# A patch tokenizer and scan front: the order of the second pair's chunks and folds on TensorE, and who makes the low parts and casts

### What does this kernel compute?

```python
main = proj(x, W_main, b_main)                 # 16x16 patches, 768 inputs, 64 channels
xl = proj(_shift2d(x, 0, -SHIFT), W_sx, b_sx)  # four shifted projections of 16 channels
xr = proj(_shift2d(x, 0, SHIFT), W_sx, b_sx)
yu = proj(_shift2d(x, -SHIFT, 0), W_sy, b_sy)
yd = proj(_shift2d(x, SHIFT, 0), W_sy, b_sy)
tok = jnp.concatenate([main, xl, xr, yu, yd], axis=-1)
h = (tok - mu) * jax.lax.rsqrt(var + EPS) * ln_g + ln_b
...
x = _layernorm(h)                              # input of both directions
xc = silu(conv(x @ in_w.T) + conv_b)           # 4 taps, 256 channels
dbc = xc @ xproj_w.T                           # 8 ranks, 16 B and 16 C rows
dt = jax.nn.softplus(dbc[..., :r] @ dt_w.T + dt_b)
h = exp(dt * A) * h + (dt * xc) * B            # along the tokens
y = sum over states of h * C
```

### What does the change do?

On TensorE the second pair's neighbour rounds and the folds stand at other places; `out_w`'s fold is cut in two and comes before the convolution; the step sizes of half 1 come first and wait for the ranks alone, half 0 waits for the residual. Low parts of the second pair: four of six are made by VectorE, two by GpSimd, after the first pair's tokens. ScalarE makes high parts in another order, loads the softplus table in place of the logarithm's after the convolution's SiLU, and copies the selector and the flipped input between the SiLU table load and the SiLU. The casts of B and C (`bc`, `part2`) go from ScalarE to VectorE. The loads of `out_w` and `w2` are issued earlier, those of the second direction's taps, `zw` and `w1` later. Cut to its core:

```diff
-    def silus(act, conv=None, gated=None):
+    def silus(act, conv=None, gated=None, between=None, last=LOG_EXP):
         act.preload_act_table_set(SILU)
+        if between:
+            between()
...
-        act.preload_act_table_set(LOG_EXP)
+        act.preload_act_table_set(last)
...
         block = ctx.enter_context(nc.Block())
         small = [(S.center[:], I.center), (S.cols[:], I.cols), (S.mean[:], I.mean)]
-        late = [(S.xpw[:], I.xproj), (S.dtw[96:96 + R], I.dt_w), (sel, I.sel), (S.ident[:], I.ident),
-                (S.zw[:], I.in_w_z), (S.w1[:], I.ffn_w1)]
+        late = [(S.xpw[:], I.xproj), (S.dtw[96:96 + R], I.dt_w), (sel, I.sel), (S.ident[:], I.ident)]
         def half_of(x):
             return slice(x * HALF * D, (x + 1) * HALF * D)
...
             sp.dma_start(taps[:, 0], I.taps[:, 0]).then_inc(taps_in[0], 16)
             for x in range(HALF):
                 pixels(1, x)
-            sp.dma_start(taps[:, 1], I.taps[:, 1]).then_inc(taps_in[1], 16)
+            for dst, src in ((out_w, I.out_w), (w2, I.ffn_w2)):
+                sp.dma_start(dst, src).then_inc(fold_in, 16)
             for dst, src in late:
                 sp.dma_start(dst, src).then_inc(late_in, 16)
-            for dst, src in ((out_w, I.out_w), (w2, I.ffn_w2)):
-                sp.dma_start(dst, src).then_inc(fold_in, 16)
+            sp.dma_start(taps[:, 1], I.taps[:, 1]).then_inc(taps_in[1], 16)
+            for dst, src in ((S.zw[:], I.in_w_z), (S.w1[:], I.ffn_w1)):
+                sp.dma_start(dst, src).then_inc(last_in, 16)
             M.spread_first_b(sp)
         @block.tensor
         def _(pe):
-            def chunk(n, c):
+            def chunk(n, c, rounds):
                 pe.wait_ge(s.high.sem, s.high.at(n, c + 1))
                 pe.wait_ge(s.low.sem, s.low.at(n, c + 1))
...
                 for j, (w, pixels) in enumerate(((wh, ph), (wh, pl), (wl, ph))):
                     mm = nc.tensor.matmul(tok_ps[:, n, 0:TP], w[:, c * D:(c + 1) * D], pixels[:, n, c],
                                           start=(c == 0 and j == 0), stop=False, skip_group_check=True)
-                for r in ROUNDS_AT.get(c, ()):
-                    if n == 0 and r == 0:
-                        pe.wait_ge(w_in[2], 16)
-                    mm = around(S, tok_ps[:, n, 0:TP], pix[:, n], r, last=(r == len(AROUND) - 1))
+                for r in rounds:
+                    mm = neighbours(n, r)
                 mm.then_inc(s.tok.sem, 1)
+            def neighbours(n, r):
+                if n == 0 and r == 0:
+                    pe.wait_ge(w_in[2], 16)
+                return around(S, tok_ps[:, n, 0:TP], pix[:, n], r, last=(r == len(AROUND) - 1))
+            def fold_out_project(d):
+                for half in range(2):
+                    at = slice((2 * d + half) * D, (2 * d + half + 1) * D)
+                    mm = nc.tensor.matmul(fold_out[:, at], out_w[:, d, half * D:(half + 1) * D], S.center[:],
+                                          start=True, stop=True)
+                return mm
+            def step_size(half):
+                bank = M.B if half else M.A
+                nc.tensor.matmul(bank[:, 0:T], S.dtw[96:96 + R, 0, half * D:(half + 1) * D], M.ranks[96:96 + R],
+                                 start=True, stop=True).then_inc(M.s.dtp.sem, 1)
             for c in range(CH):
-                chunk(0, c)
+                chunk(0, c, ROUNDS_AT.get(c, ()))
             pe.wait_ge(small_in, 16 * len(small))
             pe.wait_ge(s.raw.sem, s.raw.at(0))
             nc.tensor.matmul(cen[:, 0:TP], S.center[:], nrm[:, 0:TP], start=True, stop=True).then_inc(s.mid.sem, 1)
             nc.tensor.matmul(fold_w2[:, 0:1], S.center[:], col(S, "ffn_b2"), start=True, stop=True)\
                 .then_inc(bias_pe, 1)
-            chunk(1, 0)
+            chunk(1, 0, ())
+            pe.wait_ge(pix_part[1][1], 16)
+            neighbours(1, 0)
             pe.wait_ge(s.sq.sem, s.sq.at(0))
             nc.tensor.matmul(var[:, 0:TP], S.mean[:], sq[:, 0:TP], start=True, stop=True).then_inc(s.var.sem, 1)
-            chunk(1, 1)
-            chunk(1, 2)
+            chunk(1, 1, ())
+            chunk(1, 2, (1,))
             pe.wait_ge(s.h.sem, s.h.at(0))
             pe.wait_ge(cls_in, 1)
             nc.tensor.matmul(cen[:, 0:T], S.center[:], S.h[:, 0:T], start=True, stop=True).then_inc(s.cen.sem, 1)
+            pe.wait_ge(fold_in, 32)
+            fold_out_project(0)
             pe.wait_ge(s.sq2.sem, s.sq2.at(0))
             nc.tensor.matmul(var[:, 0:T], S.mean[:], sq, start=True, stop=True).then_inc(s.var2.sem, 1)
-            chunk(1, 3)
+            fold_out_project(1).then_inc(folded_pe, 1)
+            chunk(1, 3, ())
             pe.wait_ge(convw_in, 1)
             pe.wait_ge(s.x.sem, s.x.at(0))
             for half in range(2):
                 M.conv(pe, 0, 0, half, range(TAPS))
-            chunk(1, 4)
+            chunk(1, 4, ())
             pe.wait_ge(late_in, 16 * len(late))
             M.project_pe(pe, 0, 0, 7)
-            pe.wait_ge(fold_in, 32)
+            neighbours(1, 2)
+            pe.wait_ge(M.s.dtr.sem, 1)
+            step_size(1)
+            pe.wait_ge(M.s.res1.sem, 1)
+            step_size(0)
             pe.wait_ge(bias_in, 1)
-            for d in range(2):
-                for half in range(2):
-                    at = slice((2 * d + half) * D, (2 * d + half + 1) * D)
-                    mm = nc.tensor.matmul(fold_out[:, at], out_w[:, d, half * D:(half + 1) * D], S.center[:],
-                                          start=True, stop=True)
-            mm.then_inc(folded_pe, 1)
-            M.project_pe(pe, 0, 0, 9)
-            chunk(1, 5)
             for k in range(FF):
                 mm = nc.tensor.matmul(fold_w2[:, k * D:(k + 1) * D], w2[:, k * D:(k + 1) * D], S.center[:],
                                       start=True, stop=True)
             mm.then_inc(folded_pe, 1)
+            chunk(1, 5, (3,))
+            pe.wait_ge(last_in, 32)
         @block.scalar
         def _(act):
...
             nc.scalar.activation(nrm[:, 0:TP], tok_ps[:, 0, 0:TP], ACT.Identity, bias=col(S, "tok_bias"))\
                 .then_inc(s.raw.sem, 1)
             high(1, 0)
+            high(1, 1)
             square(TP, s.mid, s.sq)
-            high(1, 1)
+            for c in (2, 3):
+                high(1, c)
             inverse_root(TP, s.var, s.log, s.rec)
-            for c in (2, 3):
+            for c in (4, 5):
                 high(1, c)
             for d in range(2):
                 a = COLS[f"a_log{d}"][0]
                 nc.scalar.activation(S.neg_a[:, d], S.cols[:, a:a + 2 * NS].rearrange("p (h s) -> p h s", h=2),
                                      ACT.Exp).then_inc(a_exp, 1)
             square(T, s.cen, s.sq2)
-            high(1, 4)
             inverse_root(T, s.var2, s.log2, s.rec2)
-            high(1, 5)
-            M.silus(act, (0, 0))
+            def beside_conv():
+                act.wait_ge(late_in, 16 * len(late))
+                nc.scalar.activation(S.sel[:], sel, ACT.Copy)
+                act.wait_ge(flip_cleared, 1)
+                M.flip(act, 0)
+            M.silus(act, (0, 0), between=beside_conv, last=SOFTPLUS)
             act.wait_ge(M.s.xp.sem, 1)
             nc.scalar.activation(M.ranks[96:96 + R + NS], M.A[96:96 + R + NS, 0:T], ACT.Copy).then_inc(M.s.dtr.sem, 1)
-            nc.scalar.activation(M.bc[:, 0], M.A[0:96, 0:T], ACT.Copy).then_inc(M.s.bc1.sem, 1)
-            act.preload_act_table_set(SOFTPLUS)
-            M.project_act(act, 0, 0, 9)
-            M.softplus(act, 0, 0, 0)
-            M.softplus(act, 0, 0, 1)
+            for i, half in enumerate((1, 0)):
+                act.wait_ge(M.s.dtp.sem, i + 1)
+                bank = M.B if half else M.A
+                nc.scalar.activation(S.dt[:, 0, half], bank[:, 0:T], ACT.Softplus, bias=col(S, "dt_b0", half))\
+                    .then_inc(M.s.dx.sem, 1)
             act.preload_act_table_set(LOG_EXP)
             act.wait_ge(s.tok.sem, s.tok.at(1))
             nc.scalar.activation(images(S.h[:, T:2 * T])[:, :, 1:L], images(tok_ps[:, 1, 0:TP]), ACT.Identity,
                                  bias=col(S, "tok_bias")).then_inc(s.raw.sem, 1)
-            act.wait_ge(late_in, 16 * len(late))
-            nc.scalar.activation(S.sel[:], sel, ACT.Copy)
-            act.wait_ge(flip_cleared, 1)
-            M.flip(act, 0)
         @block.gpsimd
         def _(pool):
...
                 mul.then_inc(convw_in, 1)
             conv_weights(0)
-            for c in range(CH):
+            pool.wait_ge(s.h.sem, s.h.at(0))
+            for c in (4, 5):
+                pool.wait_ge(s.low.sem, s.low.at(1, c))
                 pool.wait_ge(s.high.sem, s.high.at(1, c + 1))
                 nc.gpsimd.tensor_tensor(pl[:, 1, c], pix[:, 1, c], ph[:, 1, c], ALU.subtract).then_inc(s.low.sem, 1)
             conv_weights(1)
...
```

(27 more changed lines are left out.)

### What did one profiled run look like?

One profiled execution on the slowest core, in us unless ns is written; L12 is line 12 of the kernel. 1 busy time (PEld: TensorE's weight loads), 2 busy tenths in 40 slices (PEclk: granted clock), 3 DMA queues, 4 the chain that ended last, 5 costly groups with the idle time before them and its releaser, 6 DMA issues. The chain is left out here.

```text
span 578.2 us, 6531 instructions; the slowest of 8 cores (572.2 to 578.2 us)
## 1 busy us (share of the span) xinstructions
PE 508.6 (88%) x1992; PEld 293.2 (51%) x1992; DVE 435.9 (75%) x516; ACT 386.7 (67%) x664; POOL 328.9 (57%) x225
## 2 busy tenths in 40 slices
PE   5795989998999989988999889899698899899845
PEld 3352545554454444544445445444356567676643
DVE  3235899988899999999999999999984325544413
ACT  3355786687579868777787867788366657655404
POOL 0425589568978895979996797999621010000002
PEclk9786999999999999999999999999999899999988
DMA  8508215205232400500600500420009700000031
GB/s 259 151 3 218 89 33 194 84 1 170 65 140 63 164 1 12 215 0 3 224 1 1 208 18 2 170 73 1 0 3 313 266 0 1 1 1 0 1 111 56
DMA packets 14272, 47.93 MB, mean 83 GB/s; under 512 B 1734, under 2 KB 5771, under 8 KB 13726
## 3 DMA queue, kind: packets, MB, share of 16 engines
q1 hardware_dynamic: 13102, 46.73, 24.3%
q10 hardware_dynamic: 1136, 0.79, 0.5%
HBM read 45.46 MB, written 2.06 MB: 82 GB/s over the span
## 5 line engine op out<-in xcount | busy, mean ns | idle before, releaser
L1728 POOL TENSOR_TENSOR mb_rings<-scan 128x788 f32<-128x788 f32 x127 | 228.5, 1822 | 26.6 <-DVE mb_rings L1823 19.9
L1823 DVE TENSOR_TENSOR_SCAN mb_rings<-mb_ps,mb_rings 128x788 f32<-128x788 f32 x106 | 189.8, 1790 | 12.3 <-ACT mb_ps L1553 6.8
L1374 PE MATMUL mb_ps<-mb_rings,ident 128*128 128x394 f32 x512 | 192.5, 498 | 2.9 <-DVE mb_zs L1842 2.9
L1553 ACT ACTIVATE mb_ps<-scan,neg_a 128x394 f32<-128x394 f32 x212 | 116.9, 584 | 59.6 <-DVE mb_rings L1823 57.2
L1834 DVE TENSOR_TENSOR mb_rings<-mb_rings,mb_ps 128x788 f32<-128x788 f32 x128 | 121.4, 948 | 4.4 <-PE mb_ps L1365 3.2
L1374 PEld LDWEIGHTS mb_ps<-mb_rings,ident 128*128 128x128 f32 x512 | 95.1, 192 | 56.2 <-issue 14.3
L1365 PE MATMUL mb_ps<-mb_bc,sel 96*128 96x394 bf16 x128 | 43.1, 337 | 30.7 <-DVE mb_rings L1834 29.2
L1170 ACT ACTIVATE mb_rings<-mb_ps,cols 128x394 f32<-128x394 f32 x64 | 36.3, 591 | 34.9 <-PE mb_ps L1121 34.8
L1823 DVE TENSOR_TENSOR_SCAN mb_rings<-scan,mb_rings 128x788 f32<-128x788 f32 x22 | 53.3, 2422 | 0.5 <-POOL mb_rings L1728 0.5
L1154 PE MATMUL mb_conv_ps<-mb_rings,mw 128*128 128x394 f32 x128 | 51.5, 499 | 0.0
L1365 PEld LDWEIGHTS mb_ps<-mb_bc,sel 96*128 96x128 bf16 x128 | 12.3, 96 | 75.8 <-DVE mb_rings L1834 61.9
(11 more groups left out here) (272 smaller groups left out, 787.4 us busy)
## 6 DMA issues: line engine op xcount, KB each, us to landing
scan<-b_rows SPq DMA_DIRECT2D x31, 788.0 KB, 7.5
scan<-in_modes_w SPq DMA_DIRECT2D x4, 2048.0 KB
tk_pix<-in_pixels SPq DMA_DIRECT2D x6, 392.0 KB, 7.6
late_pix<-in_pixels SPq DMA_DIRECT2D x2, 1176.0 KB, 8.5
mw<-in_moe_w SPq DMA_DIRECT2D x2, 1024.0 KB
tk_taps<-in_taps SPq DMA_DIRECT2D x2, 512.0 KB, 9.4
out<-fi_res SPq DMA_DIRECT2D x4, 197.0 KB, 2.7
scan<-b_rows SPq DMA_DIRECT2D x1, 591.0 KB, 8.0
```

Of the source, the lines that this page charges most:

```text
L1374: mm = nc.tensor.matmul(y_ps[:, half, 0:T], S.ident[:], hc[:, k % RING, half], start=(k == 0), stop=(k == NS - 1))
L1553: return nc.scalar.activation(out, dt[:, d, half], ACT.Exp, scale=S.neg_a[:, d, half, k:k + 1])
L1728: nc.gpsimd.tensor_tensor(db[:, k % RING], dtx[:, d], bs[:, k].unsqueeze(1).to_broadcast([P, 2, T]), ALU.mult).then_inc(s.db.sem, 1)
L1823: nc.vector.tensor_tensor_scan(hst[:, k % RING].rearrange("q h t -> q (h t)"), decays.place(S, (n, d, k)), db[:, k % RING].rearrange("q h ...
```

### What were the times without the change?

| | before |
|---|---|
| time, median of 3 | 582.48 us (582.13 to 584.5) |
| profiled execution, its own time | 580.07 us |
| span of the slowest core (core 2) | 578.2 us |
| spans of the 8 cores | 576.7, 573.8, 578.2, 575.9, 577.5, 574.9, 572.2, 576.3 us |
| mean granted clock of the 8 cores | 0.978, 0.984, 0.968, 0.978, 0.983, 0.981, 0.983, 0.971 |
| busy on core 2: TensorE, VectorE, ScalarE, GpSimd | 508.6, 435.9, 386.7, 328.9 us |
| VectorE busy from 80 to 230 us, from 230 to 395 us (core 2) | 139.5 us, 162.2 us |
| the front's last instruction on core 2 (VectorE, L910) starts | 49.94 us |

### What was expected?

TensorE was taken to decide before the first scan step, VectorE from the second scan on. 1.8 us from the ranks, 1 to 2 from the slowest core's late start, 1 to 2 from the clock: 4.7 off 582.5, 577.8 us, range 574.8 to 580.8.

### What happened to the run time?

New time over old: 0.9957, so close to no change.

| | before | after |
|---|---|---|
| time, median of 22 runs each | 583.62 us | 581.07 us |
| ratio, 95% interval | | 0.9957, 0.9942 to 0.9971 (2.5 us less) |
| profiled execution, its own time | 580.07 us | 581.19 us |
| span of the slowest core | 578.2 us | 579.2 us |
| granted clock 1.00 in all of 23 to 32 us | 2 of 8 cores | 8 of 8 cores |

The profiled execution after has a longer span than the one before although its scans come earlier: behind them the part that TensorE bounds took 1.9 us longer on the mean of the cores, in stretches where its clock was granted less (0.87 and 0.88 from 420 to 460 us on cores 0 and 6, for 0.96 and 1.00 before). Two single executions do not show whether the change has a share in that.

A forecast was written before the change was run, and what follows sets the result against it.

The forecast's parts named there:

- The B rows set the start of the scans: Before the second scan: GpSimd's first product waits for the B rows until 51.0 us, and these move only with the ranks.
- Both rounds leave their places: 1.4 to 1.8 us once: TensorE's front: centring matmuls and convolution no longer wait behind neighbour rounds, about 1.4 to 1.8 us once.
- Low parts by VectorE let the second pair's chunks follow without a gap: TensorE's front: with low parts made by VectorE, the second pair's chunks follow without a gap; no size of its own.
- 1.8 us from the ranks: First term of the sum: 1.8 us; core 4 was to gain about that much without the clock.
- 1 to 2 from the slowest core's late start: Second term of the sum: 1 to 2 us more; slowest core 2 was to gain up to 3.8 us.
- 1 to 2 from the clock: Third term: 1 to 2 us; denser TensorE order keeping the clock up on most cores takes 2 to 3 us from the chain.
- From there VectorE is nearly always busy, so a shift should reach the end: From the second scan (54.76 us on core 2) on: VectorE nearly always busy, so an earlier start should reach the kernel's end.

### Why was the prediction wrong: the shift did not reach the end, and the terms of the sum overlapped?

Forecast were 577.8 us, 4.7 us less than before, in a range of 574.8 to 580.8; measured were 581.07 us and a ratio of 0.9957 (0.9942 to 0.9971), 2.5 us less. The direction was right, the size was not.

**The main cause.** The first pair's chain in the front became shorter. From its first centring matmul to the copy of the ranks (the eight rows from which the step sizes are made, copied together with the B rows) it took 18.05 us on all eight cores, where before it took 19.5 to 24.0 us, 21.5 on the mean. This gain of 3.5 us has two parts. The two cores that had TensorE's full clock from 23 to 32 us already before needed 19.5 us, so 1.5 us are the new order's. The other six, which ran the same program in the same execution and were granted 0.50 to 0.81 of the clock in that stretch, needed 21.0 to 24.0 us: the clock accounts for the other 2.0 us of the mean. After the change all eight were granted 1.00. The clock was not switched by itself, so this split rests on the comparison of the cores. In the profiled execution the chain began 1.1 us later than before, in work whose order the change leaves alone, and the ranks were copied at 36.7 to 37.9 us in place of 37.5 to 42.2.

The kernel's time is that of its slowest core, so the late cores count: the last second scan moved from 54.8 to 51.3 us. By the fifth scan only 2.1 us of this 3.5 us was left, and by the 111th 2.4 us. The times give 2.5 us.

The Trainium skill, "TensorE: Matmul & The Clock Gate", section "Part 1: The HAM clock gate", says that the engine's clock is gated to half unless recent activity releases it. The traces agree in part. On core 2 the granted clock fell to 0.50 at the end of an idle stretch of TensorE from 21.2 to 23.1 us, and with that gap filled it stayed at 1.00 on all cores. But cores 1 and 6 kept 1.00 through the same gap, and on core 7 the clock had fallen by 21 us, before the gap.

**The B rows set the start of the scans: right.** It was said that the front's end would come 4 to 5 us earlier, with some 2 us of it behind the ranks, but that the second scan would move only with the ranks. The end came 4.7 us earlier on the mean (47.2 to 42.5 us), 2.4 us of it behind the ranks. The second scan stood 11.5 to 12.1 us behind the ranks, on the mean of the cores, in all seven kernels traced. With the casts and step sizes behind the ranks put back, the front ended 1.7 us later behind them, and the kernel was at 0.9962 of before, the changed kernel's time within the interval.

**"Both rounds leave their places: 1.4 to 1.8 us once", without the clock: right in size, by luck.** At the full clock the chain gained 1.5 us, but not from the places of the rounds. The 1.44 us of a round had been read from a core at half clock; at the full clock it took 0.82. In the kernel before with only the rounds moved, the four cores at the full clock needed 20.5 us from the first centring matmul to the ranks, 1.0 us more than with the rounds in their old places, and the kernel gained nothing (582.57 and 583.07 us beside 582.6). With all low parts of the second pair back on GpSimd in the changed kernel the chain took 19.1 us on seven of eight cores, so the low parts on VectorE are worth 1.1 us of it.

**"Low parts by VectorE let the second pair's chunks follow without a gap": not the reason.** With the low parts back on GpSimd the gap of 1.9 us near 22 us did not come back, and with the rounds moved alone TensorE still idled 2.1 to 2.3 us there for a low part. It closes by something else in the change, most likely the earlier high parts.

**The sum: overlapping terms.** "1.8 us from the ranks, 1 to 2 from the slowest core's late start, 1 to 2 from the clock" counts the clock twice. The slowest core was late because its clock was low: core 2, granted 0.50, needed 23.1 us for the chain, though it had begun it 0.8 us earlier than the mean. What the terms had to add up to, the move of the last second scan, was 3.5 us and not 4.7. The clock's term alone measured 2.0 us on the mean of the cores and 4.4 on the core that lost most (23.95 us for 19.53).

**"From there VectorE is nearly always busy, so a shift should reach the end": this is the step that failed.** From the ranks to the 111th scan the changed kernel needs 335.6 us where the kernel before needed 334.3, on the mean of the cores. Two things took the 1.3 us. The pixels of the third pair are loaded behind the B rows, and ScalarE, which issues in order, waited for them for 3.05 to 4.74 us on every core, against 0.16 to 3.39 before. The fifth scan stood 23.1 us behind the ranks, before 21.8; by the sixth 0.6 us of this loss was left. And a later scan that reads both inputs from SBUF now started behind GpSimd's product in place of ahead of it, on all eight cores: it took 3.06 to 3.35 us, where seven of eight had 1.96 to 1.98 before, and the 14th scan stood 1.6 us further behind the ranks than before. Between the 49th and the 65th scan 0.35 us came back.

With ScalarE's and GpSimd's splits of those pixels into high and low parts placed two scan steps later the wait was gone, the stretch to the 111th scan was 334.3 us, and the kernel took 0.9936 of before (0.9913 to 0.996). With the same shift in the kernel before, that stretch was 335.1 us and the ratio 0.9982. So with the wait removed the traces show the whole gain of the ranks arriving at the 111th scan. In the times the change is then worth 2.7 us for 2.5, too near to tell apart (the 2.7 has an interval of about 1 to 4.4 us). The size of the loss rests on the traces, one execution of each kernel, and what the TensorE-bound part behind the 111th scan keeps of the gain stays open.

What keeps the clock up was narrowed and not settled. With all low parts back on GpSimd seven of eight cores kept it and the ratio was 0.9962, so the low parts on VectorE are not needed; the rounds alone are not enough (four of eight). The rest, the high parts ahead of the inverse root, the folds in the gaps, and the order of the loads, was not tried apart.

### What carries over to other kernels?

When work is put earlier, list what the later stage waits for by the time at which each thing is released: the second scan kept its distance from the ranks to within 0.6 us, on the mean of the cores, whatever the front's end did. Then follow each engine that issues in order into that stage for a wait on data which hasn't moved, as ScalarE's for the pixels; an engine that is "busy 90%" downstream does not promise that a shift goes through. Price a move on the cores at the full clock as well as on the slowest one: where the two differ, the difference is the clock's and comes once. And measure a chain from the instruction that starts it, not from the start of the program: core 6 copied its ranks at 37.8 us in both kernels, and yet its chain had become 1.5 us shorter.

### What did the runs show of the hardware?

A scan with both inputs in SBUF and a GpSimd product that also reads both inputs there overlapped in the kernel before and in the changed one, and the one that started second paid. With the scan 0.26 us ahead the scan took 1.96 us and the product 3.23; with the product 0.12 us ahead the product took 1.75 us and the scan 3.28. So it was on every core of the two traces, with 0.06 to 0.32 us between the two starts: a few tenths of a microsecond in the phase of the two engines decide which is held up. With the scan held up, the scans behind it came 1.1 us later.

The cores of one execution, with one program, were granted different clocks from 23 to 32 us (0.50 to 1.00 before the change), and the same chain took 19.5 to 24.0 us by it.

The load of 1,176 KB of pixels, queued behind the B rows, took 10.2 to 15.3 us from its issue to its first use in the kernel before and 14.6 to 17.1 us in the changed kernel, where it was issued 1.4 to 7.4 us earlier. Its first use moved from 59.8 to 59.2 us on the mean of the cores, less even than the 2.4 us of the ranks ahead of it. After the change all cores read their B rows within 1.2 us of each other, before within 4.6 us; that they then slow each other down would fit, and was not tried.
